# A vision-tower layer on one core: the first two tiles' patch products issued back to back, value rows stored from ScalarE, value loads issued ahead of row stores

## The chip, the core and the metric

One core of a Trainium2 chip runs the whole kernel. The metric is the device time of one execution in microseconds. A comparison of two kernels uses the median of several runs of each; a difference of about 1% is what a measurement of this kernel can tell from none.

## The reference

64 images of 64x64 pixels become 1024 tokens of 256 numbers; each token passes a patch product, a small attention over the 16 tokens of its image, and a feed-forward part with two shared and eight routed experts.

```
h = patches(x) @ W.T + b + pos_emb                     # 1024 tokens, 768 -> 256
n = layernorm(h)
q = n @ W_q ;  lat = layernorm(n @ W_dkv) * gamma + beta   # 256 -> 64
k = lat @ W_uk ;  v = lat @ W_uv ;  q, k = rope(q), rope(k)
h = h + softmax(causal(q k' / 4)) v @ W_o              # 16 heads, 16 tokens per image
n = layernorm(h)
s = softmax(n @ gate_w.T) ;  top 2 of (s + gate_bias)
h = h + sum over the chosen e of s_e * ((silu(n w1_e') * (n w3_e')) w2_e')
      + (silu(n sw1') * (n sw3')) sw2'
```

## The kernel before, in words

The 1024 tokens are cut into 8 tiles of 128 tokens (8 images each). Every engine has its own program, written out by hand, and the engines meet through semaphores. In the first part, up to about 113 us, each engine runs `for c in SLOTS: slot(c)`. A slot works on several tiles at once, each at another stage: on TensorE (line 983) slot `c` holds the patch product of tile c+3 (`embed_a`, `embed_b`, line 876), the latent transpose, values, keys and key and query transposes of tile c+2, the scores of tile c+1 (`scores`, line 933), and the attention output of tile c (`exps_t`, `attend`, also line 933, `attended_t`, `o_proj`), then the transpose and gate of tiles c-1 and c-2. A stage whose tile number lies outside 0 to 7 is left out. `SLOTS` is `range(-4, TILES + 2)`, so the first slots hold little: the patch product of tile 0 stands in slot -3, that of tile 1 in slot -2, behind tile 0's token transpose (`tokens_t`, line 861) and its query and latent product (`q_latent`, line 855).

For one tile the chain in front of its scores is this: TensorE's patch product; VectorE adds position and bias (`embedded`, line 583) and takes the statistics (lines 568 to 572); GpSimd makes the inverse deviation (line 360); VectorE writes the normed tokens `xn` (line 578); TensorE transposes them (line 861), ScalarE copies them to `xnT` (line 430), TensorE computes queries and latent (line 855); VectorE and GpSimd norm the latent `lat` (lines 568 to 578, 373, 375) and turn the queries (lines 596, 381); TensorE transposes `lat` (line 905), ScalarE copies it to `latT`; TensorE computes values and keys (line 855, tiles `wkv`, `latT`); VectorE turns the keys (`kc`, `ks`, `kr`, lines 596, 609), TensorE transposes them, and ScalarE spreads them by head in eight activations into `kx` (line 451, a part of `blk`).

Values take a way through DRAM. ScalarE copies tile g's values to `vn[g % 2]` (`values_copy`, line 438, tile `blk`) and signals `vn_ok`. SyncE stores them (`values_out`, line 299) and, when the store has landed (`vn_out`) and `attend` of tile g-2 has finished with the buffer (`pv_ps`), loads them back spread by head with eight DMAs of 16 KB (`values_in`, line 310). `attend(g)` waits for all eight (`vx_in`).

SyncE's queue is in order too. Slot `c` of it holds, in this order: the store of tile c-1's normed rows (`ffn_rows`, line 319, which waits for `xn2_ok`), the value load of tile c+1, the patch load of tile c+5 (`patches`, line 288), the value store of tile c+2, and the weights of expert c (lines 314, 315). ScalarE issues three loads at launch (lines 424 to 426, the last is tile 1's patches `xt1`); SyncE issues the others.

Behind the slots come routing on VectorE (113 to 158 us, with the shared experts beside it), the routed experts (158 to 219 us) and the final sums. The change doesn't touch these.

Of the kernel before, what the change touches and what calls it, by code (L numbers as in the profile page):

```python
# [37 lines left out]
P = 128  # L38
# [12 lines left out]
TILES = TOKENS // P  # L51
# [50 lines left out]
def run(stage, g):  # L102

    if 0 <= g < TILES:
        stage(g)


SLOTS = range(-4, TILES + 2)


def build(nc, xp, w_emb, w_qd, w_kv, w_o, w_gs, w_s2, w_e13, w_e2, rows, consts, out):
    ctx = ExitStack()
    with ctx:
# [121 lines left out]
        s = {n: sem(n) for n in names}  # L235
# [42 lines left out]
        def _(sp):  # L278
# [15 lines left out]
            patches(3)  # L294
            v_tok = v_rows.rearrange("(g a k) (f h d) -> g h k f a d", g=TILES, k=T, f=HALF, h=HPH)

            def values_out(g):
                sp.wait_ge(s["vn_ok"], g + 1)
                sp.dma_start(v_rows[g * P:(g + 1) * P, :], vn[g % 2]).then_inc(vn_out[g % 2], 16)

            def values_in(g):

                u = g % 2
# [15 lines left out]
                sp.dma_start(xn_rows[g * P:(g + 1) * P, :], xn2[g % 2][:]).then_inc(xn2_free[g % 2], 16)  # L319

            def slot(c):
                run(ffn_rows, c - 1)
                run(values_in, c + 1)
                if c > -2:
                    run(patches, c + 5)
                run(values_out, c + 2)
                run(expert_weights, c)

            for c in SLOTS:
# [14 lines left out]
        def _(pool):  # L344
# [44 lines left out]

            pool.wait_ge(s["ld_const"], 16)  # L390
            pool.wait_ge(s["ld_row"], 16)
            for c in SLOTS:
                slot(c)

# [28 lines left out]
        def _(act):  # L423
# [4 lines left out]
            def copy(dst, src, ready, at, done):  # L428
                act.wait_ge(s[ready], at)
                nc.scalar.copy(dst, src).then_inc(s[done], 1)  # L430
# [4 lines left out]
            def values_copy(g):  # L435
                if g > 1:
                    act.wait_ge(vn_out[g % 2], 16 * (g // 2))
                copy(vn[g % 2], pj[g % 2][0][:, 0:D], "v_ps", g + 1, "vn_ok")

            def tokens_copy(g):  # L440
                copy(xnT[g % 2][:], pj[g % 2][1][:, 0:D], "xnT_ps", g + 1, "xnT_ok")
# [32 lines left out]
            def slot(c):  # L474
                if c == TILES + 1:
                    shared_T(1)
                run(ffn_copy, c - 2)
                run(tokens_copy, c + 2)
                run(queries_copy, c + 1)
                run(exp, c)  # L480
                if c == TILES:
                    shared_T(0)
                run(key_blocks_a, c + 1)
                run(exps_copy, c)
                run(key_blocks_b, c + 1)
                if c == TILES - 1:
                    shared(1)
                run(latent_copy, c + 2)
                if c == TILES - 3:
                    shared(0)  # L490
                run(values_copy, c + 2)
                run(attended_copy, c)
# [6 lines left out]
            def shared_T(g):  # L499
                copy(hsT[g % 2][:], shared_banks(g)[0][:], "hsT_ps", g + 1, "hsT_ok")  # L500

            for c in SLOTS:
                slot(c)
            shared(2)
# [55 lines left out]
        def _(dve):  # L560
# [137 lines left out]
                nc.vector.tensor_tensor(acc[:, g, :], shared_banks(g)[1][:, 0:D], acc[:, g, :], ALU.add).then_inc(s["acc_ok"], 1)  # L698

            dve.wait_ge(s["posb_ok"], 1)  # L700
            for c in SLOTS:
                slot(c)

# [147 lines left out]
        def _(pe):  # L851
# [28 lines left out]
            def embed_a(g):  # L880
                embed(g, range(KF // 2))

            def embed_b(g):
                embed(g, range(KF // 2, KF))

            def tokens_t(g):
                if g == 0:
                    pe.wait_ge(s["ld_const"], 16)
                pe.wait_ge(s["xn_ok"], g + 1)
                if g > 1:  # L890
                    pe.wait_ge(s["kx_ok"], 2 * (g - 1))
                transposed(pj[g % 2][1], xn[g % 2], KD, "xnT_ps")
# [21 lines left out]
            def keys(g):  # L914
                product(pj[g % 2][1][:, 0:D], [(latT[g % 2][:], wkv[:, 0:D])]).then_inc(s["k_ps"], 1)
# [148 lines left out]
            for _ in range(3):  # L1064
                nc.tensor.matmul(bank[7][:], zeros[:, 0:P], zeros[:, 0:512], start=True, stop=True)
            pe.wait_ge(s["ld_emb0"], 16)
            for c in SLOTS:
                slot(c)

# [170 lines left out]
```

## Time and profile before

| what | us |
|---|---|
| median of 3 runs | 237.71 (237.56 to 239.93) |
| the profiled execution, its own time | 238.49 |
| span inside it that the profile covers | 236.6 |
| TensorE busy | 204.2 (86% of the span) |
| VectorE busy | 147.7 (62%) |
| ScalarE busy | 97.2 (41%) |
| GpSimd busy | 76.4 (32%) |
| mean granted TensorE clock | 0.95 of full speed |

Of the chain of waits that ended last TensorE holds 65% of the span, VectorE 19%, DMA 7%, and 3% stands as "issue", which is time in which the waiting engine waited for nothing that the profile names. A busy share is a mean over stages with different limits, so the rows below are read by stage: the start up to about 28 us, and the slots up to about 113 us.

### The profile page before, as it was taken

Reading aid. Unit: us, or ns where it says so; the run is one execution under the profiler, and the core shown is the slowest. Engines: PE = TensorE matmul, PEld = TensorE weight load, DVE = VectorE, ACT = ScalarE, POOL = GpSimd, SP = SyncE. Lnnn points to the kernel's source line nnn. Section 1 sums busy time; section 2 is a strip of 40 time slices with the busy share of each in tenths; the row PEclk is TensorE's granted clock in tenths of the full one; section 3 lists DMA queues with packets and bytes.
Section 4 is the critical chain, followed back from the end, with each engine's and each line's share of the span. In section 5 each row is a group of like instructions: output and inputs, shape, how many; then the busy total and the mean of one; then the engine's idle time right before and its main releaser. Section 6 shows DMA issues by size and latency. Waiting matters only on the chain.

```text
span 236.6 us, 4081 instructions
## 1 busy us (share of the span) xinstructions
PE 204.2 (86%) x1418; PEld 153.4 (65%) x1418; DVE 147.7 (62%) x393; ACT 97.2 (41%) x250; POOL 76.4 (32%) x117
## 2 busy tenths in 40 slices
PE   7487999999999989859989686119999999999993
PEld 3365777787877755547546475017888888887572
DVE  0325588887787855723799729994665665664245
ACT  2002573665636656303847312003554554554220
POOL 9112430522415220000000017103577777734300
PEclk9959999999999999979999889858999999999999
DMA  6952233527465264455000002100232332421294
GB/s 240 364 237 89 22 92 39 209 45 250 82 195 155 57 188 82 128 147 177 0 0 0 3 0 90 44 0 27 74 103 94 108 110 89 103 78 44 80 347 174
DMA packets 28867, 25.82 MB, mean 109 GB/s; under 512 B 19120, under 2 KB 22192, under 8 KB 28720
## 3 DMA queue, kind: packets, MB, share of 16 engines
q1 hardware_dynamic: 25632, 17.85, 25.7%
q0 software_dynamic: 2208, 6.03, 8.3%
q10 hardware_dynamic: 1008, 1.69, 2.0%
q8 instruction: 12, 0.20, 0.3%
q14 instruction: 7, 0.06, 0.1%
HBM read 19.39 MB, written 6.16 MB: 108 GB/s over the span
## 4 chain that ended last, share of the span: by engine, by line
PE 65%; DVE 19%; DMA 7%; issue 3%; ACT 2%; POOL 1%; SPq 1%; DVEq 0%; POOLq 0%; ACTq 0%
PE bank L855 37%; PE bank L861 10%; PE bank L876 7%; PE bank L933 7%; DVE we13l L806 4%; DMA row<-rows 3%; DMA blk<-y_rows 3%; PE bank L1091 2%; DVE we2l L806 2%; PE bank L1058 2%; ACT blk L451 1%; DMA y_rows<-ks,tb 1%; DVE hs L690 1%; DVE hs L684 1%; DVE acc L698 1%
## 5 line engine op out<-in xcount | busy, mean ns | idle before, releaser
L855 PE MATMUL bank<-we13h,xgT 128*128 x92 | 30.0, 408 | 9.8 <-DVE xgT L813 9.8
L360 POOL TENSOR_TENSOR st<-st,cst 128x1 f32<-128x1 f32 x24 | 13.4, 561 | 74.0 <-DVE st L572 74.0
L855 PE MATMUL bank<-wgs,xn2T 128*128 128x512 f32 (+1 forms) x96 | 33.1, 476 | 0.0
L451 ACT ACTIVATE blk<-bank,cst 128x256 f32<-128x256 f32 x64 | 25.1, 484 | 7.7 <-PE bank L861 7.7
L876 PE MATMUL bank<-wemb,xt 128*128 128x256 f32 x96 | 24.7, 401 | 0.0
L855 PEld LDWEIGHTS bank<-we13h,xgT 128*128 128x128 f32 x92 | 16.2, 195 | 12.2 <-issue 10.2
L531 ACT ACTIVATE qr<-bank 128x256 f32<-128x256 f32 x23 | 8.8, 384 | 36.3 <-PE bank L855 36.3
L818 DVE SCALAR_TENSOR_TENSOR kr<-qr,bank 128x256 f32<-128x256 f32 x23 | 9.7, 422 | 22.4 <-ACT qr L531 22.4
L400 POOL DMA_INDIRECT qc<-xn_rows,tb x12 | 11.9, 993 | 34.6 <-DVE tb L792 31.2
L855 PEld LDWEIGHTS bank<-wgs,xn2T 128*128 128x128 f32 x96 | 15.7, 191 | 10.7 <-issue 10.5
L876 PEld LDWEIGHTS bank<-wemb,xt 128*128 128x128 f32 x96 | 18.5, 203 | 3.3 <-DMA wemb<-w_emb 0.6
L855 PE MATMUL bank<-we2h,ehT 128*128 x92 | 20.4, 303 | 0.0
L1058 PE MATMUL bank<-ws,hsT 128*128 128x256 f32 x64 | 15.8, 395 | 5.0 <-DVE acc L698 5.0
L1058 PEld LDWEIGHTS bank<-ws,hsT 128*128 128x128 f32 x64 | 12.0, 194 | 8.5 <-issue 5.9
L400 POOL DMA_INDIRECT qs<-xn_rows,tb x11 | 10.6, 964 | 16.9 <-PE bank L861 14.2
L406 POOL DMA_INDIRECT y_rows<-kc,tb x12 | 11.9, 988 | 9.3 <-ACT kc L430 7.4
L855 PE MATMUL bank<-we13l,xgT 128*128 x46 | 14.6, 400 | 0.0
L855 PEld LDWEIGHTS bank<-we2h,ehT 128*128 128x128 f32 x92 | 14.0, 189 | 0.6 <-issue 0.6
L430 ACT COPY hsT<-bank 128x512 f32<-128x512 f32 x8 | 4.7, 587 | 21.5 <-PE bank L861 21.5
L933 PE MATMUL bank<-blk,pT 128*32 128x128 f32 x256 | 9.1, 283 | 4.3 <-issue 4.3
L406 POOL DMA_INDIRECT y_rows<-ks,tb x11 | 10.9, 989 | 5.6 <-ACT ks L430 2.9
L861 PE MATMUL bank<-cst,kr 128*128 128x128 f32 x62 | 11.9, 273 | 0.5 <-DVE kr L821 0.5
(146 smaller groups left out, 413.2 us busy)
## 6 DMA issues: line engine op xcount, KB each, us to landing
we<-w_e SPq DMA_DIRECT2D x8, 512.0 KB, 4.0
xt<-xp SPq DMA_DIRECT2D x7, 384.0 KB, 3.7
we<-w_e SPq DMA_DIRECT2D x8, 256.0 KB, 4.3
blk<-y_rows SPq DMA_DIRECT2D x4, 512.0 KB, 5.5
wgs<-w_gs SPq DMA_DIRECT2D x1, 1032.0 KB, 9.9
v_rows<-blk SPq DMA_DIRECT2D x8, 128.0 KB, 2.6
blk<-v_rows SPq DMA_DIRECT2D x64, 16.0 KB, 2.3
xn_rows<-xn SPq DMA_DIRECT2D x8, 128.0 KB, 2.7
```

Of the source, the lines that this page charges most:

```text
L360: nc.gpsimd.tensor_tensor(st[u][:, src + 1:src + 2], st[u][:, src:src + 1], cst[:, C_MHALF:C_MHALF + 1], ALU.pow).then_inc(s[tag + "_rstd" ...
L400: nc.gpsimd.indirect_dma_start(out=xg[j % RING], out_offset=None, in_=xn_rows, in_offset=bass.IndirectOffsetOnAxis(ap=tb[:, 1, j:j + 1], a ...
L406: nc.gpsimd.indirect_dma_start(out=y_rows, out_offset=bass.IndirectOffsetOnAxis(ap=tb[:, 2, j:j + 1], axis=0), in_=ye[j % RING], in_offset ...
L451: m = nc.scalar.activation(kx[u][:, :, hd, :], pj[u][1][:, 0:D].rearrange("p (a k) -> p a k", k=T), ACT.Copy, scale=cst[:, C_HEAD + hd:C_H ...
L531: nc.scalar.activation(et[b], bank[2 + b][:, 0:INTER], ACT.Tanh, scale=0.5).then_inc(s["e_tanh"], 1)
L806: nc.vector.tensor_tensor(low, w, high.bitcast(F32), ALU.subtract).then_inc(s["w_low"], 1)
L818: nc.vector.scalar_tensor_tensor(eh[b], et[b], 1.0, hps[:, 0:INTER], ALU.add, ALU.mult).then_inc(s["e_gate"], 1)
L855: m = nc.tensor.matmul(dst, a, b, start=n == 0, stop=n == len(pairs) - 1)
L861: m = nc.tensor.transpose(dst[:, b * P:(b + 1) * P], src[:, b * P:(b + 1) * P], ident)
L876: m = nc.tensor.matmul(pj[u][0][:, 0:D], xt[u][:, k, :], wemb[:, k, :], start=k == 0, stop=k == KF - 1)
L933: m = nc.tensor.matmul(b[n * QG:(n + 1) * QG, gr * P:(gr + 1) * P], zone(queries, hf, im), blocks(hf * IPT + im), start=hf == 0, stop=hf = ...
L1058: m = nc.tensor.matmul(shared_banks(g)[1][:, 0:D], hsT[g % 2][:, k * P:(k + 1) * P], ws2[:, k, :], start=k == 0 and g < LATE, stop=k == KS ...
```

## The change

Four things change. First, `SLOTS` begins at -1, and what stood in slots -4 to -2 is written out by hand ahead of the loop on each engine, in another order: TensorE computes the patch products of tiles 0 and 1 directly behind each other, then token transpose and query product of tile 0, the same of tile 1, and only then tile 0's latent transpose, values and keys. VectorE, GpSimd and ScalarE follow that order. Second, the store of each tile's values is issued by ScalarE directly behind the copy that makes them, with a wait for that copy. Third, SyncE issues a slot's value load ahead of the row store; both used to stand the other way round, and the value store is gone from its queue. Fourth, `patches` needs no condition any more, since the loop begins at -1.

```diff
-SLOTS = range(-4, TILES + 2)
+SLOTS = range(-1, TILES + 2)
 ...
-            def values_out(g):
-                sp.wait_ge(s["vn_ok"], g + 1)
-                sp.dma_start(v_rows[g * P:(g + 1) * P, :], vn[g % 2]).then_inc(vn_out[g % 2], 16)
 ...
             def slot(c):
+                run(values_in, c + 1)
                 run(ffn_rows, c - 1)
-                run(values_in, c + 1)
-                if c > -2:
-                    run(patches, c + 5)
-                run(values_out, c + 2)
+                run(patches, c + 5)
                 run(expert_weights, c)
 ... GpSimd
+            rstd_tokens(0)
+            rstd_tokens(1)
+            latent(0)
+            turned_queries(0)
+            latent(1)
+            turned_queries(1)
+            rstd_tokens(2)
 ... ScalarE
                 copy(vn[g % 2], pj[g % 2][0][:, 0:D], "v_ps", g + 1, "vn_ok")
+                act.wait_ge(s["vn_ok"], g + 1)
+                act.dma_start(v_rows[g * P:(g + 1) * P, :], vn[g % 2]).then_inc(vn_out[g % 2], 16)
 ...
-                run(tokens_copy, c + 2)
+                if c > -1:
+                    run(tokens_copy, c + 2)
 ...
+            tokens_copy(0)
+            tokens_copy(1)
+            latent_copy(0)
+            values_copy(0)
 ... VectorE
+            embedded(0)
+            norm_tokens(0)
+            embedded(1)
+            latent_stats(0)
+            norm_tokens(1)
+            norm_latent(0)
+            turn_queries(0)
+            latent_stats(1)
+            turn_keys(0)
+            norm_latent(1)
+            turn_queries(1)
+            embedded(2)
 ... TensorE
+            for g in (0, 1):
+                embed_a(g)
+                embed_b(g)
+            for g in (0, 1):
+                tokens_t(g)
+                q_latent(g)
+            latent_t(0)
+            values(0)
+            keys(0)
+            queries_t(0)
+            keys_t(0)
```

The following rows are TensorE's program of before from the middle of tile 0's patch product on. `xt0` and `xt1` are the patches of tiles 0 and 1, `xn` their normed tokens, `wqd` the weights of queries and latent.

```order
L876 MATMUL bank0<-wemb,xt0 128x256 x2
L861 MATMUL bank1<-cst,xn0 128x128 [waits xn_ok,ld_const]
L861 MATMUL bank1<-cst,xn0 128x128
L855 MATMUL bank0<-wqd,xnT0 128x320 [waits xnT_ok,ld_qd]
L855 MATMUL bank0<-wqd,xnT0 128x320
L876 MATMUL bank2<-wemb,xt1 128x256 [waits x_in1]
L876 MATMUL bank2<-wemb,xt1 128x256 x5
L905 MATMUL bank1<-cst,lat0 128x128 [waits lat_ok,padded]
L855 MATMUL bank0<-wkv,latT0 128x256 [waits qs_ok,latT_ok,ld_kv]
L855 MATMUL bank1<-wkv,latT0 128x256
L861 MATMUL bank3<-cst,xn1 128x128 [waits xn_ok]
```

The same place in the changed kernel, where the lines of the product helpers have moved from 855, 861, 876 and 905 to 875, 881, 896 and 925:

```order
L896 MATMUL bank0<-wemb,xt0 128x256 x2
L896 MATMUL bank2<-wemb,xt1 128x256 [waits x_in1]
L896 MATMUL bank2<-wemb,xt1 128x256 x5
L881 MATMUL bank1<-cst,xn0 128x128 [waits xn_ok,ld_const]
L881 MATMUL bank1<-cst,xn0 128x128
L875 MATMUL bank0<-wqd,xnT0 128x320 [waits xnT_ok,ld_qd]
L875 MATMUL bank0<-wqd,xnT0 128x320
L881 MATMUL bank3<-cst,xn1 128x128 [waits xn_ok]
L881 MATMUL bank3<-cst,xn1 128x128
L875 MATMUL bank2<-wqd,xnT1 128x320 [waits xnT_ok]
L875 MATMUL bank2<-wqd,xnT1 128x320
L925 MATMUL bank1<-cst,lat0 128x128 [waits lat_ok,padded]
```

Tile 1's six patch products have moved ahead of tile 0's transpose, and tile 1's transpose and query product ahead of tile 0's latent transpose.

SyncE's program of before in slots 5 and 6, where `xn2` are the normed rows, `v_rows` the values in DRAM and `we13`, `we2` the experts' weights:

```order
L319 DMA xn_rows<-xn20 128x256 [waits xn2_ok]
L310 DMA blk<-v_rows 16x16x16 [waits vn_out0,pv_ps]
L310 DMA blk<-v_rows 16x16x16 x7
L299 DMA v_rows<-blk 128x256 [waits vn_ok]
L314 DMA we13<-w_e13 128x1024
L315 DMA we2<-w_e2 128x512
L319 DMA xn_rows<-xn21 128x256 [waits xn2_ok]
L310 DMA blk<-v_rows 16x16x16 [waits vn_out1,pv_ps]
L310 DMA blk<-v_rows 16x16x16 x7
```

The same slots in the changed kernel (the value load is line 306 there, the row store 315, the weights 310 and 311):

```order
L306 DMA blk<-v_rows 16x16x16 [waits vn_out0,pv_ps]
L306 DMA blk<-v_rows 16x16x16 x7
L315 DMA xn_rows<-xn20 128x256 [waits xn2_ok]
L310 DMA we13<-w_e13 128x1024
L311 DMA we2<-w_e2 128x512
L306 DMA blk<-v_rows 16x16x16 [waits vn_out1,pv_ps]
L306 DMA blk<-v_rows 16x16x16 x7
L315 DMA xn_rows<-xn21 128x256 [waits xn2_ok]
```

The value load now stands directly behind the weights of the slot before, with the row store behind it, and the value store has left this queue.

ScalarE's program around tile 4's values in the changed kernel (`oT` is the transposed attention output that `o_proj` on TensorE waits for):

```order
L431 COPY latT0<-bank1 64x128 [waits latT_ps]
L431 COPY blk<-bank0 128x256 [waits v_ps,vn_out0]
L441 DMA v_rows<-blk 128x256 [waits vn_ok]
L431 COPY oT0<-bank5 128x256 [waits oT_ps]
L431 COPY xn2T<-bank7 128x256 [waits xn2T_ps]
```

The DMA in the middle is new; in the program of before the `oT` copy follows the value copy directly.

## Rows read from the trace of the kernel before

**Rows 1.** Chain of waits: start us, us, what held it.
```profile
24.66 3.04 ACT blk L451 x8
...
74.12 0.28 issue
...
83.41 0.78 issue
...
96.59 1.48 PE bank L855 x8
...
100.05 3.22 issue
...
106.70 1.71 PE bank L855 x8
```
**Rows 2.** Windows: stretch, length, busy us (count) per engine, PEclk, DMA share, GB/s.
```profile
8.60:12.00 3.40, 0.02 (x1) 0.05 (x1) 2.02 (x6) 0.00 (x0) 0.57 (x1) 0.95 1.08 335
12.00:14.90 2.90, 2.35 (x5) 1.41 (x6) 0.00 (x0) 0.37 (x1) 0.00 (x0) 0.50 0.99 403
...
19.80:24.40 4.60, 3.10 (x15) 2.06 (x15) 2.63 (x8) 1.28 (x4) 0.55 (x1) 1.00 0.32 114
```
**Rows 3.** Timeline of the start: start us, us, engine, line, op [idle before <-releaser].
```profile
1.64 0.45 ACTq L426 DMA_DIRECT2D xt<-xp  x1
...
11.42 0.41 DVE L578 TENSOR_SCALAR xn<-acc,st 128x256 f32<-128x256 f32 x1 [0.79 <-POOL st L360]
...
19.54 0.27 PE L905 MATMUL bank<-cst,lat 128*128 128x128 f32 x1
...
20.21 1.10 PE L855 MATMUL bank<-wkv,latT 64*128 64x256 f32 x4 [0.40 <-issue]
...
22.02 0.42 DVE L596 TENSOR_TENSOR kc<-bank,cst 128x256 f32<-128x256 f32 x1
...
22.16 0.44 PE L861 MATMUL bank<-cst,xn 128*128 128x128 f32 x2 [0.86 <-DVE xn L578]
...
22.80 0.43 DVE L609 TENSOR_TENSOR kr<-kc,ks 128x256 f32<-128x256 f32 x1
...
23.06 1.34 PE L855 MATMUL bank<-wqd,xnT 128*128 128x320 f32 x4 [0.24 <-ACT xnT L430]
...
24.46 2.76 PE L876 MATMUL bank<-wemb,xt 128*128 128x256 f32 x12
...
24.93 0.15 DVE L572 TENSOR_SCALAR st<-st 128x1 f32<-128x1 f32 x1
```
**Rows 4.** DMA issues of the page: engine, count, KB each, us from issue to landing.
```profile
blk<-v_rows SPq DMA_DIRECT2D x64, 16.0 KB, 2.3
...
xt<-xp ACTq DMA_DIRECT2D x1, 384.0 KB, 7.8
```
**Rows 5.** SyncE's queue at slots 6 and 7, same columns as the timeline.
```profile
95.80 0.33 SPq L319 DMA_DIRECT2D xn_rows<-xn  x1
96.22 5.46 SPq L310 DMA_DIRECT2D blk<-v_rows  x8
...
106.50 1.11 SPq L315 DMA_DIRECT2D we<-w_e  x1
```
**Rows 6.** Line 299, the eight value stores: landing times.
```profile
DMA to landing us min/median/max: 1.7/2.6/4.2
```
**Rows 7.** Timeline of slots 5 and 6, ScalarE and TensorE.
```profile
87.25 0.37 ACT L430 COPY blk<-bank 128x256 f32<-128x256 f32 x1 [0.94 <-PE bank L855]
...
88.00 0.37 ACT L430 COPY oT<-bank 128x256 f32<-128x256 f32 x1 [0.37 <-PE bank L861]
...
88.42 0.73 PEld L855 LDWEIGHTS bank<-wo,oT 128*128 128x128 f32 x4 [0.26 <-ACT oT L430]
...
93.80 1.08 PE L933 MATMUL bank<-blk,pT 128*32 128x128 f32 x32
```
**Rows 8.** Line 557, four stores from ScalarE: issue ns min/median/max.
```profile
L557 ACTq DMA_DIRECT2D out<-acc x4: 339/369/372, 229.7 to 234.0; - x4
```

## The prediction

> **What bounds the kernel now.** I read the chain of waits first, then the windows for the granted clock, then the timeline of the two places where the chain is not solid TensorE work. From about 28 us to 113 us the chain is TensorE's own instructions one behind the other, with small exceptions; the reader is to see that the other engines only matter there if they make TensorE wait. Three pieces are called "issue" [rows 1]: 0.28 us at 74.12, 0.78 us at 83.41 and 3.22 us at 100.05. All three stand directly ahead of an `attend` (line 933), that of tiles 4, 5 and 7. The second place is the start: the eight key activations on ScalarE begin at 24.66 [rows 1], and from their end tile 0's scores and everything later follow.
>
> What the "issue" pieces wait for is found in SyncE's queue. The eight value loads of tile 7 are issued from 96.22 to 101.68 [rows 5]; the last issue begins about 0.6 us before that end and such a load lands 2.3 us after its issue [rows 4], so at 103.3. The piece at 100.05 ends at 103.27. So `attend(7)` waited for its values. These loads began at 96.22 because the row store ahead of them in the queue went out at 95.80 [rows 5], though the values had been copied out at 87.62 [rows 7]. About 5 us are lost in the queue.
>
> **The start, part by part.** Before, TensorE did nothing from 8.60 to 12.00 (0.02 us busy), and from then on it ran at a granted clock of 0.50, the 1.2 GHz level, in the stretch 12.00 to 14.90 [rows 2]. Now tile 1's patch product stands there. Its patches are issued at 1.64 [rows 3] and land 7.8 us later [rows 4], at 9.45. Twelve matmuls at the full clock take 2.76 us (line 876) [rows 3]: 9.55 to 12.3. The idle stretch shrinks to 0.9 us, and I take the clock to stay at 1.00.
>
> I follow the new order with handoffs measured at the full clock. Tile 0's `xn` is there at 11.83 [rows 3], so its transpose starts when the patch product ends, at 12.35. From a token transpose to the query product took 0.90 (22.16 to 23.06) and the product 1.34 [rows 3]: done at 14.6. Here VectorE is in order: latent statistics of tile 0 come ahead of tile 1's `xn`. The statistics end 0.68 after the product (24.40 to 25.08), and `xn` takes 0.41 [rows 3]: 15.7. Tile 1's transpose, copy and query product take 0.06 + 0.90 + 1.34: 18.0. Tile 0's latent is normed on VectorE and GpSimd beside this and is ready earlier, so its transpose begins at 18.0. From that transpose to the end of the keys took 1.77 (19.54 to 21.31), from `kc` to the end of `kr` 1.21 (22.02 to 23.23) [rows 3], and the transposes of the keys 0.4: ScalarE's key activations begin at about 21.3, where they began at 24.66. **Gain 3.4 us.** Tile 2's patch product is behind them in TensorE's order and runs beside them, as before; its patches are issued when tile 0's are used up, as before. Bounds: if all handoffs are 0.1 us shorter it is 3.9; if the clock falls it is much less (first rival).
>
> **The value loads.** In the new order SyncE reaches the load of tile 7 as soon as the weights of slot 5 are issued. Its remaining wait is for the value store: issued at about 87.65, right behind the copy, landed 2.6 us later, 4.2 at worst [rows 6], so between 90.3 and 91.9. Eight issues take 5.46 [rows 5] and the last lands 1.7 us after its issue's end: 97.4 to 99.0. `attend(7)` wants them at 100.05, so the piece of 3.22 us goes. The pieces of 0.28 and 0.78 go too, since those loads move forward by the same 4 to 6 us. What is late next is TensorE's own work. **Gain 4.3 us**, with the slack at tile 7 of 1.1 us at the worst of these landings. The row stores behind the loads go out at most one or two us later than now, and nobody reads those rows before routing has ended. The weights behind them keep their place relative to TensorE's work.
>
> **The clock behind the gap.** The 3.22 us without work are followed by slow matmuls. From the start of `attend(7)` at 103.27 to the output product at 106.70 [rows 1] are 3.43 us; in the slot before, from 93.80 [rows 7] to 96.59 [rows 1], 2.79. The output product group itself takes 1.71 against 1.48 [rows 1]. With no gap I expect the clock to stay: **gain 0.9 us**.
>
> **The stores on ScalarE.** Each waits for ScalarE's own copy and then takes its issue time. Four stores of the same size from ScalarE took 0.34 to 0.37 us [rows 8]. Queued behind it is the `oT` copy, for which TensorE's output product waits; between the value copy's end at 87.62 and the `oT` copy at 88.00 ScalarE had 0.37 us free [rows 7]. So a store of 0.04 + 0.36 + 0.04 pushes the copy by about 0.07, and TensorE has no slack there (its weight load waited 0.26 us for this copy at 88.42 [rows 7]). Six tiles, 2 to 7, have an output product behind them; the stores of tiles 0 and 1 lie beside VectorE's or TensorE's work. Bounds: below nothing is excluded, since an instruction is added; above, the dearest issue in the trace took 1.11 us, on SyncE's queue beside weight loads [rows 5], which would be 0.8 late six times, 4.8 us. I take 0.1 each, near the four ScalarE stores: **loss 0.6 us**. What leaves SyncE's queue is not on the path.
>
> The two DMA queues meet at one point, and the Trainium skill bears on it. "Perfetto Trace Analysis", section on the hardware-generated DMA instruction, says that the issuing sequencers share one descriptor generator, locked by one at a time, and that the time waited for the lock is inside the profiled issue. By that rule a store could be as long as two issues where SyncE is issuing weights, as in slots 1 and 2, and the sum would lose a little over 0.6; no row here shows two queues meeting at such a small store.
>
> **Sum.** 3.4 + 4.3 + 0.9 - 0.6 = 8.0 us. The profiled execution took 238.49 (a span of 236.6 and 1.9 around it), so it would become 230.5. The median of the runs is 0.8 us lower than that execution; against it the forecast is **229.7 us**, 3.4% faster.
>
> **Rivals.**
> *The clock falls in the start all the same.* For it: the new order has TensorE wait about 1.1 us for tile 1's `xn` and several times 0.4 us, and its work between 14 and 18 us is thin. Against it: in 19.80 to 24.40 TensorE was busy 3.10 of 4.60 us and kept 1.00 [rows 2]. Price: the second query product, values and keys, and part of tile 2's patch product at half speed, about 2.5 us. Time 232.2.
>
> *The values are late still.* The store of tile 7's values goes out just behind an expert's weights, whose packets it shares the DMA engines with. If it lands 2 to 3 us later than the worst row [rows 6], `attend(7)` waits 1 to 2 us again, and the clock's 0.9 is lost: 2 to 3 us less gain, 232.3; with the whole gap back it is 233.9. Against it: before, these stores were issued beside weights too. The Trainium skill, "DMA: Bandwidth & Descriptors", section "Issuing engines are not separate DMA queues", says that transfers started from different engines run on the same 16 DMA engines and interleave, so that another issuer saves only issue time. By it the landing doesn't get shorter by the move to ScalarE, which is what I have assumed.
>
> *The stores are dear.* At the upper bound of 4.8 us the sum is 3.8 and the time 233.9; together with late values it would be within 1% of now.
>
> *Slower: a store holds ScalarE until it has landed.* Then each costs 2.6 us [rows 6] less the free 0.37, 2.2 us, and the six cost 13.4: the time is 242.5. The point from which the kernel is slower is 1.4 us per store beyond the free time. Against it speak the four stores of 0.37 [rows 8].
>
> **How the numbers follow.** The forecast holds 0.60, the clock rival 0.17, late values 0.12, dear stores 0.08 (most of it within 1%, as it would come with late values), the slower one 0.03. A measurement of this kernel can tell about 1% from no change, which is 235.3 and below for faster: 0.92 faster, 0.05 same, 0.03 slower. The range reaches down to 227.8 (a start that gains 3.9, no cost on ScalarE, and half a microsecond of chance in the median) and up to 233.6, which takes in the clock rival and most of the late values.
>
> **What would show it.** Right: tile 1's patch product at 9.5 with clock 1.00 throughout 5 to 30 us; key activations at about 21.3; `attend(7)` directly behind the product ahead of it with no "issue" piece, and no half-clock stretch there; ScalarE's stores of 0.35 us and an `oT` copy about 0.45 us behind each value copy. In the middle slots the spacing grows by no more than 0.1 us. Wrong: a stretch of 0.50 between 12 and 22 us; value loads of tile 7 that begin later than 93; an idle piece ahead of each output product of 0.3 us or more.

## The result, and the profile after

| | median us | executions |
|---|---|---|
| before | 238.09 | 4, 237.56 to 239.93 |
| changed kernel | 228.73 | 4, 228.54 to 230.37 |

The ratio is 0.959 with a 95% interval of 0.952 to 0.967, so the change takes 4.1% off. Ratios and intervals here leave out executions more than 1.5% above the fastest of the same kernel, which leaves two of six in e4 and too few for a ratio in e2. The profiled execution of the changed kernel took 230.37 us (span 228.6), which is the slowest of its four; that of before took 238.49. The two traces differ by 8.12 us, and it lies as follows (scores(0) is the first score matmul of tile 0, attend(7) the first of tile 7's attention, "routing" VectorE's first reduction over all tiles):

| point in the program | before | after | gained up to here |
|---|---|---|---|
| scores(0) begins | 27.75 | 25.38 | 2.37 |
| attend(7) begins | 103.28 | 97.00 | 6.28 |
| routing begins | 113.34 | 106.00 | 7.34 |
| first gathered rows ready for an expert (VectorE, `xgT`) | 158.12 | 150.78 | 7.34 |
| end of the span | 236.6 | 228.6 | 8.0 |

The last 0.7 us are a DMA near the end, for whose chain 6.34 us stood before and 5.67 stand now. Nothing between 113 and 158 us has become shorter. So 7.34 of the 8.0 us are gained in three stretches that the prediction had named: 2.37 us in the start, 3.91 between scores(0) and attend(7), and 1.06 behind attend(7).

**The start.** The windows of the changed kernel, over the stretches of [rows 2]; columns are stretch, length, busy us and count of TensorE, its weight loads, VectorE, ScalarE and GpSimd, then the granted clock, DMA share and GB/s:

```profile
8.60:12.00 3.40, 2.52 (x12) 2.24 (x13) 2.02 (x6) 0.00 (x0) 0.57 (x1) 1.00 1.09 349
12.00:14.90 2.90, 1.87 (x8) 0.93 (x6) 1.59 (x6) 0.37 (x1) 0.56 (x1) 1.00 0.97 395
...
19.80:24.40 4.60, 3.83 (x13) 3.05 (x13) 1.65 (x5) 3.40 (x9) 1.46 (x4) 0.66 0.19 39
```

In the first two stretches TensorE now has work, 2.52 us where it had 0.02, and the clock stays at 1.00 where it was 0.50 in the second. But in 19.80 to 24.40, where before had 1.00, it is 0.66. The timeline of the changed kernel names who paid (start us, us, engine, line, operation, idle before it and its releaser):

```profile
9.48 2.86 PE L896 MATMUL bank<-wemb,xt 128*128 128x256 f32 x12 [0.89 <-DMA xt<-xp]
...
15.02 0.40 DVE L586 TENSOR_SCALAR xn<-acc,st 128x256 f32<-128x256 f32 x1
...
15.47 0.44 PE L881 MATMUL bank<-cst,xn 128*128 128x128 f32 x2 [1.05 <-DVE xn L586]
...
20.90 4.44 PE L896 MATMUL bank<-wemb,xt 128*128 128x256 f32 x12
...
21.10 3.03 ACT L454 ACTIVATE blk<-bank,cst 128x256 f32<-128x256 f32 x8 [0.84 <-PE bank L881]
...
25.38 1.08 PE L953 MATMUL bank<-blk,qT 128*32 128x128 f32 x32
```

Tile 1's patch product begins at 9.48 and ScalarE's key activations at 21.10, 3.56 us ahead of the 24.66 of before [rows 1]. They end at 24.13. The scores could have followed there, but tile 2's patch product, ahead of them in TensorE's order, took 4.44 us at a partly halved clock where it took 2.76 before [rows 3]. That holds the scores until 25.38. So of 3.56 us gained at the activations, 2.37 are left.

**The slots.** The chain of waits of before held three "issue" pieces of 0.28, 0.78 and 3.22 us [rows 1], each ahead of an attend. The chain after has none there. SyncE's queue in slots 5 and 6 and attend(7) of the changed kernel, from the timeline:

```profile
79.90 5.14 SPq L306 DMA_DIRECT2D blk<-v_rows  x8
85.08 0.61 SPq L315 DMA_DIRECT2D xn_rows<-xn  x1
85.74 1.82 SPq L310 DMA_DIRECT2D we<-w_e  x1
87.60 0.43 SPq L311 DMA_DIRECT2D we<-w_e  x1
88.45 5.14 SPq L306 DMA_DIRECT2D blk<-v_rows  x8
...
95.19 1.88 PE L875 MATMUL bank<-wgs,xn2T 128*128 128x512 f32 x4
97.00 1.08 PE L953 MATMUL bank<-blk,pT 128*32 128x128 f32 x32
...
99.59 1.13 PE L875 MATMUL bank<-wo,oT 128*128 128x256 f32 x4
```

Tile 7's loads are issued from 88.45 to 93.59, where they stood at 96.22 to 101.68 [rows 5], and attend(7) begins the moment the product ahead of it is through. The weights' issue of 1.82 us at 85.74 is longer than any in [rows 5]; it costs TensorE nothing here, as no gap follows. From attend(7) to the output product are 2.59 us, where before had 3.43.

**The stores.** ScalarE in slot 4 of the changed kernel, beside which [rows 7] shows slot 5 of before:

```profile
65.37 0.37 ACT L431 COPY blk<-bank 128x256 f32<-128x256 f32 x1 [1.43 <-PE bank L875]
65.78 0.34 ACTq L441 DMA_DIRECT2D v_rows<-blk  x1
66.16 0.37 ACT L431 COPY oT<-bank 128x256 f32<-128x256 f32 x1 [0.41 <-PE bank L881]
66.58 1.13 PE L875 MATMUL bank<-wo,oT 128*128 128x256 f32 x4
```

The store's wait and issue fit between the two copies: from the end of one to the start of the other are 0.42 us, where before had 0.38. The view of all eight stores (issue ns min/median/max, first to last start) and how long they took to land:

```profile
L441 ACTq DMA_DIRECT2D v_rows<-blk x8: 326/335/363, 19.3 to 84.6; - x8
...
DMA to landing us min/median/max: 1.7/3.3/4.3
```

None took longer than 363 ns, and they landed no sooner than the eight of SyncE with their median of 2.6 [rows 6]. That another issuer gives no quicker transfer agrees with what the Trainium skill says in "DMA: Bandwidth & Descriptors", section "Issuing engines are not separate DMA queues".

### The profile page after: what moved, and what is told of

It reads as the page before. It is cut to its first block, busy times and chain, and to the rows that moved or that the text cites. A ratio compares the mean times of both kernels' runs of the same rounds, so it can differ in the third digit from the quotient of the medians.

```text
span 228.6 us, 4081 instructions
## 1 busy us (share of the span) xinstructions
PE 202.1 (88%) x1418; PEld 151.2 (66%) x1418; DVE 147.5 (65%) x393; ACT 97.2 (43%) x250; POOL 76.5 (33%) x117
## 4 chain that ended last, share of the span: by engine, by line
PE 66%; DVE 20%; DMA 7%; ACT 2%; issue 2%; ACTq 1%; POOL 1%; SPq 0%; POOLq 0%; DVEq 0%
PE bank L875 37%; PE bank L881 9%; PE bank L896 9%; PE bank L953 7%; DVE we13l L826 4%; DMA xt<-xp 3%; DMA blk<-y_rows 2%; DVE we2l L826 2%; PE bank L1122 2%; PE bank L1078 2%; DMA y_rows<-ks,tb 1%; DVE acc L706 1%; DVE hs L698 1%; DVE hs L692 1%; PE bank L925 1%
## 5 line engine op out<-in xcount | busy, mean ns | idle before, releaser
L896 PE MATMUL bank<-wemb,xt 128*128 128x256 f32 x96 | 25.2, 406 | 1.0 <-DMA xt<-xp 0.9
L841 DVE SCALAR_TENSOR_TENSOR kr<-kr,tg,bank 128x256 f32<-128x256 f32 x23 | 11.0, 480 | 0.8
```

The lines of the kernel that those rows point to most:

```text
L841: nc.vector.scalar_tensor_tensor(eh[b], eh[b], tg[:, 1, j:j + 1], hps[:, INTER:2 * INTER], ALU.mult, ALU.mult).then_inc(s["eh_ok"], 1)
L896: m = nc.tensor.matmul(pj[u][0][:, 0:D], xt[u][:, k, :], wemb[:, k, :], start=k == 0, stop=k == KF - 1)
```

## The experiments

Each was timed in five rounds with before beside it on its chip. The three groups e1 to e4, e5 to e8 and e9 to e11 ran on different chips, so kernels of different groups are compared by their ratios. The table gives medians and, from each trace, the start of scores(0), of attend(7) and of routing. A ratio is that to before, with its interval; of each kernel there is one trace, so the last three columns are single samples.

| kernel | median us | ratio | scores(0) | attend(7) | routing |
|---|---|---|---|---|---|
| before (first trace) | 238.09 | 1 | 27.75 | 103.28 | 113.34 |
| after (first trace) | 228.73 | 0.959 [0.952, 0.967] | 25.38 | 97.00 | 106.00 |
| e1, changed kernel again | 228.81 | 0.960 [0.957, 0.964] | 24.40 | 95.62 | 104.62 |
| e2, start alone | 235.65 | none given | 24.37 | 100.50 | 110.62 |
| e3, queues alone | 230.88 | 0.967 [0.964, 0.970] | 26.84 | 98.07 | 107.07 |
| e4, before with fill | 238.71 | 0.990 [0.982, 0.998] | 26.52 | 103.19 | 114.30 |
| e5, store on SyncE | 230.43 | 0.960 [0.954, 0.966] | 24.38 | 95.98 | 104.98 |
| e6, row store first | 236.32 | 0.989 [0.984, 0.993] | 25.64 | 102.20 | 112.26 |
| e7, two stores | 234.12 | 0.982 [0.977, 0.986] | 25.74 | 100.55 | 109.55 |
| e8, changed with fill | 229.65 | 0.963 [0.959, 0.967] | 24.21 | 95.48 | 104.49 |
| e9, xn of tile 1 first | 229.90 | 0.961 [0.957, 0.966] | 24.13 | 95.35 | 104.35 |
| e10, fill before routing | 228.11 | 0.955 [0.951, 0.959] | 24.35 | 95.61 | 104.61 |
| e11, e9 and e10 | 229.02 | 0.956 [0.952, 0.962] | 24.14 | 95.39 | 104.39 |

The kernel before took 238.69 us beside e1 to e4, 238.99 beside e5 to e8 and 239.52 beside e9 to e11. e4, e8, e10 and e11 add matmuls whose results nobody reads, and e7 stores each tile's values twice. The others compute what the reference does.

**e1: the changed kernel again.** No edit.

> The changed kernel once more, unchanged, for its spread. In its profiled execution the granted clock was 0.66 between 19.80 and 24.40 us and tile 2's patch product took 4.4 us where 2.8 us is the full-speed time, although the median of its runs was 1.6 us below that execution. Theory A (that stretch of half clock comes in some executions and not in others): a new profile may show the patch product at 2.8 us, with tile 0's scores about 1.2 us earlier, near 24.2 instead of 25.4, and the ratio to the kernel before is near 0.960. Theory B (the stretch belongs to the new order and is always there): the patch product is at 4.4 us again and scores begin at 25.4.

Its profiled execution took 227.8 us, 2.6 less than the first one of the same kernel. Its timeline shows tile 2's patch product and the scores:

```profile
21.12 2.76 PE L896 MATMUL bank<-wemb,xt 128*128 128x256 f32 x12
...
24.40 1.08 PE L953 MATMUL bank<-blk,qT 128*32 128x128 f32 x32 [0.41 <-ACT blk L454]
```

Here the product took 2.76 and the scores wait for ScalarE's key activations, as the prediction had it. Up to this point the gain against before is 3.35 us. So the clock fall in the start comes in some executions of one kernel and not in others. In the first trace it made the scores 0.98 us later than here, and attend(7) 1.38 us later (97.00 against 95.62), as the stages behind tile 2's patch product were late too.

**e2: the new start alone,** with SyncE's queue as it was. The edit, against the changed kernel, with the definition of `values_out` left out:

```diff
 ... SyncE
             def slot(c):
-                run(values_in, c + 1)
                 run(ffn_rows, c - 1)
+                run(values_in, c + 1)
                 run(patches, c + 5)
+                run(values_out, c + 2)
                 run(expert_weights, c)
 ...
+            values_out(0)
             for c in SLOTS:
 ... ScalarE
-                act.wait_ge(s["vn_ok"], g + 1)
-                act.dma_start(v_rows[g * P:(g + 1) * P, :], vn[g % 2]).then_inc(vn_out[g % 2], 16)
```

> The new order of the first slots on every engine, with the value stores back on SyncE's queue in their old place and the row stores ahead of the value loads. Theory A (two gains that add): 2.4 to 3.5 us less than before, ratio 0.985 to 0.990; the issue pieces ahead of attend of tiles 4, 5 and 7 stay, the last about 3.2 us. Rival (the start's gain is given back, since the value loads pace the slots): ratio 0.995 to 1.005, with a larger piece ahead of attend(7).

It took 235.65 us, 3.0 less than the 238.69 of before, over a spread of 231.74 to 236.36; the difference of the medians is all that can be given. Its chain of waits keeps the pieces ahead of the attends:

```profile
60.90 0.34 issue
...
80.15 0.68 issue
...
96.70 3.79 issue
```

They sum to 4.81 us where before had 4.28. A tile that starts earlier waits longer for values that leave the queue late, so in these traces 0.6 of the start's 3.4 us is given back: from scores(0) to attend(7) are 76.13 us where before had 75.53.

**e3: the queues alone,** with the old start (`SLOTS` from -4, nothing by hand ahead of the loop), the store on ScalarE and the value load ahead of the row store. A part of the edit, against the changed kernel; the other engines' lines ahead of the loop go as well:

```diff
-SLOTS = range(-1, TILES + 2)
+SLOTS = range(-4, TILES + 2)
 ... TensorE
-            for g in (0, 1):
-                embed_a(g)
-                embed_b(g)
-            for g in (0, 1):
-                tokens_t(g)
-                q_latent(g)
 ...
```

> The old order of the first slots, with ScalarE's stores and SyncE's value loads ahead of the row stores. Theory A: the three pieces of 4.3 us and about 1.0 us of half clock behind the last go, 0.4 us is lost to the stores: 4.9 us less than before, ratio 0.979. Rival (the stores were only affordable in the new order): less than 3 us, ratio above 0.987. Together with the run of the front alone the two gains should add to that of the whole change.

It took 230.88 us, 7.8 less. The end of slot 6 in its timeline:

```profile
96.26 1.88 PE L852 MATMUL bank<-wgs,xn2T 128*128 128x512 f32 x4
98.07 1.08 PE L930 MATMUL bank<-blk,pT 128*32 128x128 f32 x32
```

attend(7) stands directly behind the product; there is no gap. From scores(0) to attend(7) are 71.23 us, where before had 75.53, and behind attend(7) 9.00 where before had 10.06. These 5.4 us are what the queue's order accounts for, 4.9 were expected. The rest of the 7.8 lies elsewhere in the trace: the routing stretch is 1.6 us shorter, which is seen below to differ between executions, and scores(0) begins at 26.84 instead of 27.75 though TensorE's order is the old one. There tile 1's patch product took 3.65 us, where before it took 4.25:

```profile
15.14 3.65 PE L873 MATMUL bank<-wemb,xt 128*128 128x256 f32 x12
```

So the old start, too, is faster in one trace than in another, and the new start's gain at full clock is 3.35 us against before's trace and 2.44 against e3's. The queue half of the change is still the larger one. The start is worth 3.0 us by medians on the old queue (e2 against before) and 2.1 on the new one (e1 against e3); the two halves alone add to 10.8 where both together have 9.9, and the difference is less than the spread of e2.

**e6: the row store ahead of the value load,** the rest as changed.

```diff
 ... SyncE
             def slot(c):
-                run(values_in, c + 1)
                 run(ffn_rows, c - 1)
+                run(values_in, c + 1)
                 run(patches, c + 5)
```

> The changed kernel with the row store ahead of the value load in SyncE's queue again; the store stays on ScalarE. Theory A: the load of tile 7 begins again behind the row store of tile 5, the pieces of 0.3, 0.8 and 3.2 us and the half clock behind the last come back, a little smaller since the queue is shorter by one store: 3.5 to 5.3 us slower than the changed kernel. Rival (the early landing of the stores was enough): within 1 us of the changed kernel.

It took 236.32 us, ratio 0.989: two lines in other order lose about 7 us of the gain, more than the 3.5 to 5.3 expected. Against the first trace of the changed kernel, which has the same two clock falls as e6's (in the start and in the routing stretch), 4.94 of the 7.1 us lie between scores(0) and attend(7) (76.56 against 71.62) and 1.06 behind attend(7). Its chain has the pieces again, though the stores are issued by ScalarE:

```profile
72.54 0.20 issue
...
81.76 1.03 issue
...
98.69 3.51 issue
```

**e5: the store back on SyncE,** behind the patch load, the rest as changed (the definition of `values_out` is left out here).

```diff
                 run(patches, c + 5)
+                run(values_out, c + 2)
                 run(expert_weights, c)
 ...
+            values_out(0)
             for c in SLOTS:
 ... ScalarE
-                act.wait_ge(s["vn_ok"], g + 1)
-                act.dma_start(v_rows[g * P:(g + 1) * P, :], vn[g % 2]).then_inc(vn_out[g % 2], 16)
```

> The changed kernel with only the value stores moved back to SyncE's queue, behind the patch load and ahead of the weights; the value loads stay ahead of the row stores. Theory A (the place of the value load in SyncE's queue gives the gain, the store on ScalarE is no part of it and costs TensorE 0.06 us a slot): within 0.4 us of the changed kernel, rather 0.3 us below, and no issue piece ahead of attend(7). Rival (the store has to leave SyncE's queue, as it would stand behind a patch load that waits there): value loads of tile 7 later than now and at least 1 us slower than the changed kernel.

The median is 230.43 us and the ratio 0.960, the same as the changed kernel's within an interval of 0.954 to 0.966. Its chain has one piece left, ahead of attend(7), where none was expected:

```profile
95.50 0.48 issue
```

Its slots are 9.85 to 9.86 us long; with the store on ScalarE they are 9.88 to 9.89 (e1). So the store costs 0.03 us a slot on ScalarE and spares 0.48 us once at tile 7: about even. With e6 this places the gain at the gaps: it comes from the value load's place in SyncE's queue. Who issues the store makes no difference that the medians can show, with an interval of 1.4 us to either side.

**e7: every value store doubled on ScalarE,** the second into a buffer that nobody reads. The buffer and the waits for its stores are left out here:

```diff
                 act.dma_start(v_rows[g * P:(g + 1) * P, :], vn[g % 2]).then_inc(vn_out[g % 2], 16)
+                act.dma_start(v_again[g * P:(g + 1) * P, :], vn[g % 2]).then_inc(vn_again, 16)
```

> The changed kernel in which ScalarE stores each tile's values a second time, to a place that nobody reads. Theory A (a store costs its issue beyond 0.37 us of free time, and TensorE has no slack there): the second store is paid in full, 0.34 to 0.40 us in each of the six slots with an output product behind it, 2.1 to 2.4 us in all. Rival (TensorE has slack there or the delay is made up within the slot): under 1 us.

ScalarE in slot 4 of its timeline:

```profile
67.35 0.37 ACT L433 COPY blk<-bank 128x256 f32<-128x256 f32 x1 [1.45 <-PE bank L880]
67.75 0.33 ACTq L444 DMA_DIRECT2D v_rows<-blk  x1
68.12 0.46 ACTq L445 DMA_DIRECT2D v_again<-blk  x1
68.62 0.37 ACT L433 COPY oT<-bank 128x256 f32<-128x256 f32 x1 [0.90 <-PE bank L886]
69.05 1.13 PE L880 MATMUL bank<-wo,oT 128*128 128x256 f32 x4 [0.35 <-ACT oT L433]
```

The second store pushes the copy of `oT`, and TensorE now waits 0.35 us for it. A slot takes 10.40 us, 0.52 more, and from scores(0) to attend(7) are 74.81 us where the changed kernel has 71.62. The first store is nearly free because it fills time that ScalarE had; the next one is paid in full, six times. Its issue took 0.46 us and not the first one's 0.33, so the sum is 3.2 us in the trace where 2.1 to 2.4 were expected. The ratio's distance, 0.982 against 0.960, is 5.2 us, and the traces account for 3.9 (profiled executions of 234.23 and 230.37, both with both clock falls). Where the rest lies I can't say.

**e4 and e8: TensorE kept busy in the start,** of the kernel before and of the changed one, by matmuls whose results nobody reads.

```diff
 ... e4, kernel before, slot -3
                 run(attended_t, c)
+                if c == -3:
+                    fill(3, 512)
                 run(tokens_t, c + 3)
 ...
+                if c == -3:
+                    fill(1, 256)
                 run(q_latent, c + 3)
 ... e8, changed kernel
                 embed_b(g)
+                if g == 0:
+                    fill(2, 256)
 ...
                 tokens_t(g)
+                fill(1, 256)
                 q_latent(g)
+                if g == 0:
+                    fill(2, 256)
             latent_t(0)
+            fill(1, 128)
 ...
             queries_t(0)
+            fill(1, 256)
```

> The kernel before, with extra matmuls that nobody reads on TensorE ahead of tile 0's token transpose (three of 512 columns) and one of 256 columns ahead of its query product, where TensorE was idle. Nothing else is moved. It tells how much of the start's gain is the granted clock. Theory A (clock): the half-clock stretch from 12 to 18 us goes, query product 1.34 instead of 2.47 and tile 1's patch product 2.8 instead of 4.25: 2.0 to 2.6 us less than before, ratio 0.990. Rival (only the idle time counts): no change, ratio 0.998 to 1.002, or slower by what the extra matmuls delay.

> The changed kernel with extra matmuls of 128 or 256 columns that nobody reads in TensorE's short waits between 8.6 and 20.6 us. Theory A (the half clock in tile 2's patch product comes from the thin work between 12 and 20 us): the patch product takes 2.8 us in the profile, scores begin near 24.3, and the median falls by as much as the stretch costs on average, 0 to 1.2 us. Rival (the clock does not depend on it, or the fillers delay the chain): the stretch is still there, or the median is 0.2 to 0.8 us higher.

Windows of e4, columns as above:

```profile
12.00:15.00 3.00, 2.62 (x11) 1.91 (x12) 0.50 (x3) 0.37 (x1) 0.00 (x0) 1.00 0.99 403
...
20.00:22.00 2.00, 1.82 (x6) 1.12 (x4) 0.61 (x2) 0.65 (x2) 0.00 (x0) 0.51 0.10 34
```

And from its timeline:

```profile
17.16 0.30 PE L905 MATMUL bank<-cst,lat 128*128 128x128 f32 x1
...
20.48 2.50 PE L855 MATMUL bank<-wqd,xnT 128*128 128x320 f32 x4 [0.18 <-ACT xnT L430]
```

With the fill the clock is 1.00 in the stretch where before had 0.50. The transpose of tile 0's latent begins at 17.16, 2.38 us ahead of before's 19.54 [rows 3]. Then the clock falls later, at 20 us, and the second query product takes 2.50 us where it took 1.34 [rows 3]: 1.16 are given back, and scores(0) gains 1.23. At the end nothing is left, since the gaps at attend(5) and attend(7) grow to 1.18 and 3.88 us. The median is before's own (238.71 against 238.69), and the ratio of 0.990 comes from the executions of 234.44 and 237.92 us alone: a gain of a per cent is possible and not shown. e4 can't say what a start at full clock is worth in the old order, for its trace doesn't have one. As an estimate from the traces: the old order with neither fall would stand at 25.4 (27.75 less 2.38), the new one at full clock stands at 24.40. So of the 3.35 us against before's trace about 2.4 were the clock and 1.0 the order itself; that is worked out, not run.

e8 had a full clock in the start of its trace, scores(0) at 24.21, but its ratio of 0.963 is no lower than the changed kernel's 0.960. So this fill bought nothing that the medians show, and one trace can't tell whether it keeps the fall away: e1 had none without it.

**e9, e10, e11: what is still late in the changed kernel.** e9 lets VectorE make tile 1's `xn` ahead of tile 0's latent statistics, for which TensorE waits 1.05 us at 15.47 above. e10 fills TensorE's wait ahead of the last shared product before routing's result. e11 does both.

```diff
 ... e9, VectorE
             embedded(1)
-            latent_stats(0)
             norm_tokens(1)
+            latent_stats(0)
 ... e10, TensorE
             shared_up2(5)
+            for _ in range(7):
+                nc.tensor.matmul(bank[7][:, 384:512], ident, cst[:, 0:P], start=True, stop=True)
             shared_down(3)
```

> The changed kernel with one swap on VectorE: tile 1's normed tokens ahead of tile 0's latent statistics. In the changed kernel TensorE waits 1.05 us at 15.47 for tile 1's tokens, which stand behind those statistics though their deviation is ready 0.7 us earlier. Theory A (that order is on the path of the start): tile 1's token transpose starts at 14.8 and tile 0's scores 0.4 to 0.7 us earlier, near 23.8 at the full clock; median 0.4 to 0.7 us below the changed kernel, ratio near 0.958. Rival (the latent statistics, now later, are on the path as well): no gain, or up to 0.3 us slower.

> The changed kernel with seven matmuls of 128 columns that nobody reads in TensorE's 1.9 us wait in the routing stage, ahead of the down product of tile 3's shared experts. In some executions the granted clock was half there and the stage from the routing's first reduction to the first gathered tile took 44.8 us, in others 43.1. Theory A (the half clock follows that wait): the stage takes 43.1 in this profile, and the executions lose their upper values: median 0.3 to 1.2 us below the changed kernel. Rival (the fall has another cause, or comes later): the spread of the executions stays 3 us wide and the median is the same within 0.3.

> Both edits of the two runs beside it in one kernel: the swap on VectorE and the seven matmuls in the routing stage. Theory A: they add, 0.7 to 1.9 us below the changed kernel, ratio 0.953 to 0.957, the fastest version so far. Rival (neither is on the path): the same as the changed kernel within 0.3 us.

Timeline of e9:

```profile
14.56 0.41 DVE L586 TENSOR_SCALAR xn<-acc,st 128x256 f32<-128x256 f32 x1 [0.68 <-POOL st L354]
...
15.03 0.44 PE L881 MATMUL bank<-cst,xn 128*128 128x128 f32 x2 [0.32 <-DVE xn L586]
...
24.13 1.08 PE L953 MATMUL bank<-blk,qT 128*32 128x128 f32 x32 [0.42 <-ACT blk L454]
```

TensorE's wait shrinks from 1.05 to 0.32 us, but the scores come only 0.27 earlier than in e1, and neither the median nor the ratio of 0.961 shows the 0.4 to 0.7 us expected. Of e10, the chain of waits at the shared down product and the small products behind it:

```profile
124.65 1.97 PE bank L1078 x8
126.61 3.56 PE bank L1124 x32
```

In the first trace of the changed kernel the same two, in its chain, were:

```profile
126.02 2.71 PE bank L1078 x8
128.73 4.46 PE bank L1122 x32
```

They took 1.64 us longer there, at a mean clock near half: the window 127 to 129 has 0.52. From the start of routing to the first gathered rows the first trace took 44.78 us, as did before; e10 took 43.14 and e11 43.14. But e1, without any fill, took 43.10 as well. So nothing here shows that the fill did it. e10's ratio of 0.955 is the lowest, and its interval of 0.951 to 0.959 overlaps the changed kernel's; the two are not told apart. e11, which was expected to be the fastest, has a ratio of 0.956 and no gain over e10: that the two edits add is not shown.

## Why the prediction was right, point by point

The forecast was 229.7 us in a range of 227.8 to 233.6; 228.73 was measured. The time was 1.0 us too high. The gain forecast was 1.4 us too small, 8.0 against 9.4 measured; 0.4 of that is before's median, which was 237.71 when the forecast was made. One of its steps missed in the profiled execution. That the two profiled executions differ by 8.12 us, so near the 8.0 of the sum, is partly luck: the start and the stretch behind it gave less than forecast there, and cheaper stores and 0.7 us at a DMA near the end, which no term named, made up for it.

- **What the "issue" pieces are: right, and shown.** They are value loads that leave SyncE's queue late. e3 takes the pieces away without the new start, e6 brings them back by two lines, and e5 keeps the gain, within its interval, with the store on SyncE.
- **The gaps, 4.3 us: right at full clock.** The predicted 4.28 are there: scores(0) to attend(7) took 75.53 us before and 71.22 in e1, 4.31 less. In the first trace it took 71.62, 3.91 less; the 0.4 between the two are already there 5 us behind scores(0) and follow from the late patch product of tile 2. With a new or filled start on the old queue order the pieces sum to more: 4.7 to 5.4 us in e2, e4 and e6.
- **Tile 7's loads in time: right.** They are issued until 93.59, and attend(7) begins at 97.00 without a gap. The rival of late values didn't come. It is close only with the store on SyncE, where 0.48 us are lost.
- **The clock behind the gap, 0.9 us: 1.06 measured.** From attend(7) to routing took 10.06 us before and 9.00 after. The table shows that it hangs on the gap: 10.06 to 11.11 in e2, e4 and e6, whose gaps at attend(7) are 3.5 to 3.9 us, and 9.00 to 9.01 in all the others, also in e5, whose gap is 0.48.
- **The start, 3.4 us: right at full clock, 2.37 in the profiled execution.** e1 shows 3.35. Up to the key activations the working held: 21.3 was forecast, 21.10 and 21.32 were measured. The step that missed is "clock 1.00 throughout 5 to 30 us": the stretch 12 to 15 us behaved as foretold, but the clock fell at about 21 us, beside the key activations (0.82 from 20 to 22, 0.50 from 22 to 24.40). The clock rival thus happened in this execution, as in e6 and e7, where the scores begin at 25.64 and 25.74. It was priced too high: 2.5 us were expected, and 1.0 was paid at scores(0) and 1.4 by attend(7), since it struck only tile 2's patch product, which has 0.4 us of slack against ScalarE, and not the product chain ahead of it. Its argument against, that 19.80 to 24.40 kept 1.00 before, was a single execution, and that can't carry "it stays". The 24.66 that the gain is counted from was a single execution too: with the same old order e3 has 23.75, so the term is between 2.4 and 3.4 us.
- **The stores, 0.6 us: mis-sized, about 0.1 to 0.2 in all.** The sign and the mechanism were right (a slot grows by 0.03 us, not 0.1; from scores(0) to attend(7) are 71.22 us in e1 and, without its piece of 0.48, 71.12 in e5). The term was built from 0.04 + 0.36 + 0.04 against 0.37 of free time, and the issue took 0.335 in the median, so nearly all of it fits. e7 shows that the free time is used up: the next store costs 0.52 a slot.
- **A store beside SyncE's issues.** The prediction weighed that a store could take two issues' time, by what the Trainium skill says in "Perfetto Trace Analysis" of a descriptor generator that issuing sequencers lock in turn. This trace shows no such wait: six of the eight stores were issued while SyncE was issuing, and none took more than 363 ns. One of them, with the weight issue that it falls into:

```profile
75.45 0.43 SPq L311 DMA_DIRECT2D we<-w_e  x1
...
75.67 0.33 ACTq L441 DMA_DIRECT2D v_rows<-blk  x1
```

- **The slower rival, a store that holds ScalarE until it lands:** refuted by the `oT` copy at 66.16, 0.04 us behind the end of a store's issue, where no store landed sooner than 1.7 us after its own.

What is left of the underestimate is not tied to a term. The routing stretch takes 43.1 or 44.8 us by execution, in kernels that share every instruction of it: 44.8 in the traces of before, e5, e6, e7, e9 and the first of the changed kernel, 43.1 in e1 to e4 and e8. The first trace is the slow end of the changed kernel. Of the ten executions timed for the first result and for e1, the three with a mean granted clock of 0.976 or 0.977 took 227.80 to 228.61 us, the five with 0.970 took 228.54 to 229.45, and the two with 0.961 and 0.963 took 230.06 and 230.37. The trace at 0.977 has neither clock fall, that at 0.963 has both, so a median execution of the changed kernel probably has one. How often before has which was not traced, so the share of each in the difference stays open.

## What to carry to other kernels

An "issue" piece ahead of an instruction that waits for a DMA is read in the issuing queue: look at what stood ahead of that DMA there, and since when its own data were ready; here a row store in front of eight ready loads cost more than the whole new start gained. A small DMA issued by a compute engine cost here only what it exceeded the free time between its neighbours, and the second one cost its full issue, so measure that free time before moving more. A clock that stayed up in one profiled execution is one sample: take it from several executions before a term of a sum rests on it.

## What the runs showed of the hardware that was not expected

The granted clock fell in some executions of the changed kernel and not in others, at two places. In the start the scores of the changed kernel began at 25.38 in one trace and at 24.40 in the next. In the routing stretch, behind a TensorE wait of about 2 us, the two product groups shown under e10 took 7.17 us in the first trace (2.71 and 4.46) and 5.52 in e1 (1.96 and 3.56, from 124.62). The window of the first trace across them:

```profile
127.00:129.00 2.00, 2.00 (x8) 1.63 (x7) 0.26 (x1) 0.00 (x0) 0.00 (x0) 0.52 0.03 8
```

TensorE is busy throughout, and the granted clock is 0.52, close to the 1.2 GHz level. The fall in the start is worth 1.4 us by attend(7) and the one in the routing stretch 1.7; 0.5 of it is gone again by the end, so that the spans differ by 2.6 us (228.6 and 226.0). The executions of the changed kernel spread as much (227.8 to 230.37 with those of e1). And a start that is filled in one thin place need not keep its clock at the next: e4 had 1.00 from 12 to 15 us and 0.51 from 20 to 22, where before had 0.50 and 1.00 [rows 2]. That is one trace of each, so whether the fill moved the fall is not shown.

How long the half clock lasts after a long wait differs too. TensorE waits 9 to 10 us for the first gathered rows, and the second product group behind that wait took 1.38 to 1.41 us in the traces of before, of the changed kernel and of e1, but 2.33 in e2 and 2.56 in e3, where the granted clock was still 0.53 from 155 to 157 us.
